# Two passes in the round of bank pairs, a last-folded slice of the keys taken last, and one spread moved ahead

## The diff under test

- Two visits of a new kind, PASS, stand in the list, before key unit 2 and before key unit 4. They do no work and take one place of the round each, both times the pair of banks 4 and 5; every later visit so gets the pair two places on. `visited_last` finds the visit that used a pair last, across a pass.
- The scores add up the slices of the keys in the order 1, 2, 3, 0 and no longer 0, 1, 2, 3. In tile 0 the wait ahead of a bank is split: `bank_folded` (the bank is free, and the slices 1 to 3 are folded) before the bank's first matmul, `heads_folded` (the heads of slice 0) before its last three.
- The spread of WO's maximum (a transpose of a broadcast column, by which all partitions get all partitions' maxima) stands ahead of the first keys' projection, no longer behind it.
- Key unit 28 is no longer staged: its low part is VectorE's and not GpSimd's.
- GpSimd's scaling of the rows of tile 1 stands behind key unit 24 in the list, no longer behind unit 26, so ahead of its work on unit 25.
- Twelve transposes that only keep TensorE running ahead of tile 0's attention (`keep_running(12)`) are gone.

```diff
--- before.py
+++ after.py
@@ -340,13 +340,13 @@
         VALUES = B * FOURS
         ROUND = [0, 4, 6, 2]
         STAGED_VALUES = [3, 6, 9, 12, 14]
-        STAGED_KEYS = [3, 7, 11, 15, 19, 23, 25, 28]
+        STAGED_KEYS = [3, 7, 11, 15, 19, 23, 25]
         V_PIECES = [(0, 2), (2, 4), (4, 8)]
         V_GROUPS = [(0, 2), (2, 4), (4, 6), (6, 7), (7, 8)]
-        PROJECT, REMAINDER, VALUE, SPREAD, TURN, KEY = range(6)
+        PROJECT, REMAINDER, VALUE, SPREAD, TURN, KEY, PASS = range(7)
         VISITS = [(PROJECT, 0), (PROJECT, 1), (PROJECT, 2), (REMAINDER, 0), (VALUE, 0), (PROJECT, 3), (REMAINDER, 1), (VALUE, 1),
                   (SPREAD, 0), (TURN, 0), (REMAINDER, 2), (VALUE, 2), (REMAINDER, 3), (KEY, 0), (KEY, 1), (VALUE, 3), (TURN, 1),
-                  (KEY, 2), (KEY, 3), (VALUE, 4), (KEY, 4), (KEY, 5), (VALUE, 5), (TURN, 2), (KEY, 6), (KEY, 7), (VALUE, 6),
+                  (PASS, 0), (KEY, 2), (KEY, 3), (VALUE, 4), (PASS, 1), (KEY, 4), (KEY, 5), (VALUE, 5), (TURN, 2), (KEY, 6), (KEY, 7), (VALUE, 6),
                   (KEY, 8), (KEY, 9), (VALUE, 7), (TURN, 3), (KEY, 10), (KEY, 11), (VALUE, 8), (KEY, 12), (KEY, 13), (VALUE, 9),
                   (KEY, 14), (KEY, 15)]
         for n in range(10, VALUES):
@@ -360,6 +360,13 @@
         def pair_of(kind, n=0):
             return ROUND[place_of(kind, n) % len(ROUND)]
 
+
+        def visited_last(place):
+            last = place - len(ROUND)
+            return visited_last(last) if last >= 0 and VISITS[last][0] == PASS else last
+
+
+        LAST_FOLDED = (1, 2, 3, 0)
 
         def key_unit(v):
             return (1 + v % 2, v // 2) if v < 2 * HP else ((v // HP + 1) % KT, v % HP)
@@ -653,7 +660,7 @@
                     key_split(n)
                 if (kind, n) == (REMAINDER, 1):
                     x_scale(0, 0)
-                if (kind, n) == (KEY, 26):
+                if (kind, n) == (KEY, 24):
                     x_scale(0, 1)
 
             pool.wait_ge(a_done, 2 * UNITS)
@@ -1363,7 +1370,7 @@
 
             def taken_before(place):
 
-                last = place - len(ROUND)
+                last = visited_last(place)
                 if last < 0:
                     if place < len(ROUND) - 1:
                         pe.wait_ge(v_copied, (1, 3, 5)[place])
@@ -1421,13 +1428,16 @@
                                      start=True, stop=True).then_inc(a_done, 1)
 
             for place, (kind, n) in enumerate(VISITS):
+                if kind == PASS:
+                    continue
+                if kind == PROJECT and n == 0:
+                    pe.wait_ge(v_copied, 2)
+                    spread(WO, 2)
                 taken_before(place)
                 if kind == PROJECT:
                     keys_of(2 * n)
                     keys_of(2 * n + 1)
                 if (kind, n) == (PROJECT, 0):
-                    pe.wait_ge(v_copied, 2)
-                    spread(WO, 2)
                     spread(VV, 3)
                 if (kind, n) == (REMAINDER, 0):
                     pe.wait_ge(v_scaled, 3)
@@ -1448,13 +1458,18 @@
                     key_fold(n)
 
 
-            def keys_folded(n):
+            def bank_folded(n):
 
                 taken = max(v for v in range(UNITS) if pair_of(KEY, v) == n // 2 * 2)
+                pe.wait_ge(a_lo, key_highs_after(max(taken, UNITS - HP - 1)))
+                pe.wait_ge(k_stage_lo, key_staged_before(UNITS - HP))
+                pe.wait_ge(k_staged, key_staged_before(taken + 1))
+
+            def heads_folded(n):
+
                 needed = UNITS - HP + (3, 5, 7)[n]
-                pe.wait_ge(a_lo, key_highs_after(max(taken, needed)))
+                pe.wait_ge(a_lo, key_highs_after(needed))
                 pe.wait_ge(k_stage_lo, key_staged_before(needed + 1))
-                pe.wait_ge(k_staged, key_staged_before(max(taken, needed) + 1))
 
             def all_folded():
 
@@ -1467,24 +1482,24 @@
                 turned = xT_place(o, m)
                 for n, (h0, h1) in enumerate(BANKS):
                     if is_tile(o, m, 0):
-                        keys_folded(n)
+                        bank_folded(n)
                     elif is_tile(o, m, 1) and n == 0:
                         all_folded()
                     elif n == 0:
                         pe.wait_ge(exp_done, nth(o, m, HEADS) - HEADS)
                     else:
                         pe.wait_ge(exp_done, nth(o, m, HEADS) - HEADS + BANKS[n - 1][1])
-                    for k in range(KT):
+                    for k in LAST_FOLDED:
+                        if is_tile(o, m, 0) and k == LAST_FOLDED[-1]:
+                            heads_folded(n)
                         mm = split_products(s_bank(m, n), lambda s: turned[:, s, k, :],
-                                            lambda s: a_split[k][:, s, m % B, h0 * J:h1 * J], k == 0, k == KT - 1)
+                                            lambda s: a_split[k][:, s, m % B, h0 * J:h1 * J], k == LAST_FOLDED[0], k == LAST_FOLDED[-1])
                     mm.then_inc(s_done, 1)
 
             def attention(o, m):
 
                 b, turned, early = m % B, probs_place(o, m), turned_early(o, m)
                 turns = 16 if is_tile(o, m, 0) else 32
-                if is_tile(o, m, 0):
-                    keep_running(12)
                 if early:
                     pe.wait_ge(pT_parts[0], turns)
                 else:
```

## What the kernel has to compute

```python
def attention(x, context, Wq, Wk, Wv, Wo, bo):
    q, k, v = split_heads(x @ Wq), split_heads(context @ Wk), split_heads(context @ Wv)
    attn = softmax(einsum('bhid,bhjd->bhij', q, k) * 64 ** -0.5)
    out = einsum('bhij,bhjd->bhid', attn, v)
    return merge_heads(out) @ Wo + bo

def linear(x, W, b, logits, u):
    idx = argmax(log_softmax(logits) - log(-log(u)))
    return x @ W[idx] + b[idx]

x = x + tanh(g_xattn) * attention(layernorm(x), context, Wq, Wk, Wv, Wo, bo)
x = x + tanh(g_ffn) * linear(layernorm(x), W, b, logits, u)
```

## The kernel as it stood

| what | value |
|---|---|
| time, median of 3 runs | 1055.47 us (1053.39 to 1059.3) |
| the profiled execution: time, span | 1055.75 us, 1054.0 us |
| mean granted clock of TensorE | 0.998 |
| TensorE (PE) busy | 1037.3 us, 98% of the span |
| VectorE (DVE) busy | 847.1 us, 80% |
| ScalarE (ACT) busy | 742.5 us, 70% |
| GpSimd (POOL) busy | 436.9 us, 41% |
| chain that ended last | PE 91%, DVE 3%, ACT 3%; the matmuls of line 1309 alone 83% |

### Profiler output for the unedited kernel

One profiled execution on the slowest core, in us unless ns is written; L12 is line 12 of the kernel. 1 busy time (PEld: TensorE's weight loads), 2 busy tenths in 40 slices (PEclk: granted clock), 3 DMA queues, 4 the chain that ended last, 5 costly groups with the idle time before them and its releaser, 6 DMA issues.

```text
span 1054.0 us, 21876 instructions
## 1 busy us (share of the span) xinstructions
PE 1037.3 (98%) x6107; PEld 590.4 (56%) x6107; DVE 847.1 (80%) x1789; ACT 742.5 (70%) x2709; POOL 436.9 (41%) x633
## 2 busy tenths in 40 slices
PE   8998899999999999999999999999999999999998
PEld 6634455555555555555555555555555555555556
DVE  3876988888888887888888887888888887888873
ACT  3587987766776677766776677766776677776770
POOL 0575444444433343444433343444433343444411
PEclk9999999999999999999999999999999999999999
DMA  8423467655566656655576656755576666755564
GB/s 306 101 33 95 97 130 139 133 114 118 128 136 135 135 129 132 139 119 111 126 136 135 135 131 130 140 119 111 124 136 135 135 132 130 141 119 111 123 111 110
DMA packets 381688, 134.38 MB, mean 128 GB/s; under 512 B 360160, under 2 KB 361236, under 8 KB 381588
## 3 DMA queue, kind: packets, MB, share of 16 engines
q1 hardware_dynamic: 381524, 133.43, 59.4%
q0 software_dynamic: 64, 0.00, 0.0%
HBM read 27.21 MB, written 16.78 MB: 42 GB/s over the span
## 4 chain that ended last, share of the span: by engine, by line
PE 91%; DVE 3%; ACT 3%; DMA 1%; POOL 1%; issue 0%; SPq 0%; DVEq 0%; ACTq 0%
PE banks L1309 83%; PE banks L1525 3%; PE banks L1571 1%; PE banks L1339 1%; PE banks L1348 1%; ACT work L841 1%; PE banks L1412 1%; DMA fold_area<-in_L_xattn_Wv 1%; DVE vw_area L1043 1%; PE banks L1401 1%; DMA work<-work 0%; DVE fold_area L1051 0%; POOL vw_area L635 0%; ACT vw_area L794 0%; DVE work L418 0%
## 5 line engine op out<-in xcount | busy, mean ns | idle before, releaser
L841 ACT ACTIVATE work<-banks,red,cst 128x77 f32<-128x77 f32 x1024 | 410.2, 431 | 87.3 <-DVE red L1134 87.0
L1309 PE MATMUL banks<-fold_area,work 128*128 128x462 f16 (+1 forms) x2304 | 412.1, 337 | 3.1 <-DVE fold_area L1051 2.2
L1309 PE MATMUL banks<-vw_area,work 128*128 128x512 f16 x1674 | 371.4, 379 | 2.5 <-DMA work<-work 2.4
L1309 PEld LDWEIGHTS banks<-fold_area,work 128*128 128x128 f16 x2304 | 224.4, 97 | 179.0 <-issue 4.5
L1309 PEld LDWEIGHTS banks<-vw_area,work 128*128 128x128 f16 x1674 | 163.6, 98 | 187.4 <-DMA work<-work 3.2
L418 DVE SCALAR_TENSOR_TENSOR work<-work 128x256 f16<-128x256 f32 (+3 forms) x444 | 240.2, 575 | 4.3 <-ACT work L864 2.1
L841 ACT ACTIVATION_READ_ACCUMULATOR work<-banks,red,cst 128x1 f32 x1024 | 225.2, 220 | 0.0
L1132 DVE TENSOR_REDUCE stats<-banks 128x6 f32<-128x462 f32 (+1 forms) x192 | 112.1, 584 | 108.7 <-PE banks L1309 108.3
L1309 PE MATMUL banks<-work 128*128 128x256 f16 x1260 | 157.2, 272 | 0.0
L1309 PEld LDWEIGHTS banks<-work 128*128 128x128 f16 x1260 | 122.9, 98 | 30.2
L686 POOL TENSOR_TENSOR stats<-stats,cst 128x1 f32<-128x1 f32 x64 | 12.3, 192 | 285.9 <-DVE stats L1168 285.9
(11 more groups left out here) (139 smaller groups left out, 824.3 us busy)
## 6 DMA issues: line engine op xcount, KB each, us to landing
work<-in_x SPq DMA_DIRECT2D x64, 256.0 KB, 2.8
out<-work SPq DMA_DIRECT2D x64, 256.0 KB, 2.2
work<-work SPq DMA_TRANSPOSE x258, 3.0
fold_area<-in_L_xattn_Wo SPq DMA_DIRECT2D x4, 512.0 KB, 9.4
work<-in_L_ffn_W SPq DMA_DIRECT2D x2, 1024.0 KB, 7.0
fold_area<-in_L_xattn_Wq SPq DMA_DIRECT2D x2, 1024.0 KB, 12.9
fold_area<-in_L_xattn_Wk SPq DMA_DIRECT2D x2, 768.0 KB, 12.3
fold_area<-in_L_xattn_Wv SPq DMA_DIRECT2D x2, 384.0 KB, 6.8
```

The costliest lines, as they stand in the source:

```text
L841: nc.scalar.activation(probs_of(h, h + 1), s_bank(m, k)[:, (h - h0) * J:(h - h0 + 1) * J], ACT.Exp, bias=nmx[:, h:h + 1], scale=exp_scale, ...
L1309: mm = nc.tensor.matmul(ps, lhs(l), rhs(r), start=first and n == 0, stop=last and n == 2, skip_group_check=onto)
```

## Expected

Behind the first tenth of the span TensorE is 98% busy, mostly bound by its own matmuls, so the start's gain should last. Terms -1.5 + 1.0 - 2.9 = -3.4 us gave 1052.1 us, range 1048.5 to 1055.8.

## Timing with the edit

About level: a run takes 0.31% less time than it did.

| | before | changed |
|---|---|---|
| time, median of 17 runs each | 1056.25 us | 1053.66 us |
| ratio of the times | | 0.9969, 95% interval 0.9958 to 0.9980 |
| the profiled execution: time, span | 1055.75 us, 1054.0 us | 1056.02 us, 1054.2 us |

The ratio is a gain of 3.3 us, between 2.1 and 4.4 us; one of the 17 runs of the changed kernel took 1355.19 us at a mean granted clock of 0.753, and the ratio leaves it out. The two spans are no measure of the gain, as single executions of either kernel differ by more than that; what can be read from the traces are stretches between two events of the same execution. In the changed kernel's trace the values' projection gave way to the next work 2.7 us later than before (24.20 us against 21.48 us): a load of the context came late and the granted clock was 0.66 at 8 to 12 us. That stands ahead of all that was changed.

The account below looks back on a forecast made before the run.

Parts of the forecast that it names:

- Step 1: At the first fold, WO's spread before six key matmuls fills VectorE's idle 1.67 us: about -1.5 us.
- Step 2: In the fold, visits run with three bank pairs; a value visit waits 1.15 us for an eviction, mostly kept: +1.0 us.
- Step 3: At the first scores, the first bank starts 1.5 us earlier at full clock: -2.9 us, or -1.2 if the clock falls.
- Step 4: Ahead of tile 0's attention, taking out twelve transposes gives nothing, since the softmax binds there.
- Step 5: Before the first scores, VectorE takes one key unit from GpSimd into its 0.72 us idle, so its end stays.
- next claim: At the first softmax, VectorE's low part of the next rows binds; first exponential at about 93.1, before 95.99.
- The rival: First attention's 29 matmuls at half clock, some 6 us more, passes eating the start's gain: about 1060 us; slower 0.06.

## Review

### Why the prediction was right in its total and wrong in its largest term

The prediction was 1052.1 us with a range of 1048.5 to 1055.8, a gain of 3.4 us on the median known then, and "within 0.5%" as the likeliest outcome. Measured were 1053.66 us and a ratio of 0.9969 (0.9958 to 0.9980), a gain of 3.3 us. The total is met partly by luck. The largest term of its sum was only half there at an equal clock. A larger gain from the spread and one at the end of the span that the sum didn't have made up for a part of that, and the measured ratio lies 0.9 us beyond what the traces add up to.

**The main cause is the spread.** With the spread of WO's maximum moved alone, the kernel ran at 0.9978 of the time before (0.9964 to 0.9992), 2.3 us less. With everything changed but the spread, it ran at 0.9992 (0.9980 to 1.0004), which can't be told from no change. In the traces the stretch from the end of the values' projection to the second batch of key matmuls fell from 5.27 to 3.33 us, and TensorE's wait of 1.72 us for VectorE's maximum was gone. With the spread put back into the changed kernel the stretch was 5.25 us and the wait 1.72 us again.

**Step 1, the spread gives 1.5 us by filling VectorE's idle 1.67 us: right, a little small.** It gave 1.94 us in four of the five traces that have it. VectorE takes WO's maximum while TensorE projects the first keys; when the values' maximum is to be spread, both are ready. Part of the gain depends on VectorE being early: in the execution where TensorE got through the values soonest (the changed kernel without the passes), it still waited 0.46 us for VectorE, and the gain was 1.26 us.

**Step 2, the passes cost 1.0 us: the right mechanism, a term too small.** They cost 1.54 us: from the second batch of key matmuls to the last seven key units it took 58.92 us with passes, 57.38 us without. The prediction had looked at one wait, that of value unit 5 (1.06 us in the trace), and let some of it be recovered. There was another before it: key unit 2 waited 0.51 us for the low part of key unit 1. Nothing was recovered: TensorE was busy for 18.8 of the 20 us from 60 to 80 us, and for 19.0 in the trace before.

**Step 3, the first exponential comes 2.9 us earlier and this lasts to the end: the step that failed.** Against the trace before, the stretch from the last seven key units to the first exponential did fall by 3.06 us, from 11.86 to 8.80 us. Half of it is real: TensorE waited 0.67 us instead of 2.19 us ahead of the scores, 1.52 us. The other 1.54 us came from the granted clock, which fell to half in the trace before (0.50 at 92 to 94 us), so that the first matmuls of the scores ran at 1.2 GHz instead of 2.4. The prediction took this for a lasting cost of that wait. It isn't one, for two reasons:

- It does not belong to the wait. With the spread moved alone TensorE waited 2.20 us at the same place, and without the passes 2.08 us, and in both traces the clock held. At a held clock, the time from the second batch of key matmuls to the first exponential is 67.70 us with the spread alone and 67.72 us with the whole change. The 1.5 us that the earlier scores give are the 1.5 us that the passes cost.
- Where it was saved, it was mostly paid later. Of the seven traces with a full clock at the first scores, two kept it at the second attention too (the spread alone, and the change without the passes) and five lost it there. In four of the four traces that have the passes, the clock was full at the first scores and fell at the second attention, behind a wait for the transposed probabilities of 2.5 to 2.6 us: its 27 matmuls took 7.5 to 7.7 us, and 6.0 us before. The kernel before with its wait at the scores filled by 18 transposes kept its clock there too, lost it at the same later place, and took 1.0008 of the time (0.9992 to 1.0024). From the second batch of key matmuls to the scores of tile 3 it took 102.04 us before and 102.24 us in the changed kernel; 0.3 us of the later fall came back at the next attention.

The Trainium skill, on the page "TensorE: Matmul & The Clock Gate", in Part 1 on the clock gate, has the half clock as the default state that activity lifts, and says that the number of matmuls that run slow differs from run to run of the same kernel. Two traces of the changed kernel agree with the second: at 8 to 12 us the granted clock was 0.66 in one and 1.00 in the other. The first fits the falls behind idle time, but the state at the start is not seen, as the clock was 1.00 in the first 4 us of both. Ahead of the first scores, after waits of 2.08 to 2.20 us, it fell in one of three executions, each of another kernel.

**Step 4, the removed transposes give nothing: right.** With them back, the first attention began 10.36 us after the first exponential, 10.31 us without them: they stood in a wait. The ratios, 0.9981 with them and 0.9969 or 0.9976 without, can't be told apart.

**Step 5, the key unit moved from GpSimd to VectorE leaves VectorE's end where it was: right.** VectorE took six low parts in a row in 4.33 us (88.75 to 93.1 us) where it had idled 0.72 us between them before; the last one ended 6.6 us after the start of the last seven key units, and 6.7 us before. The prediction's next claim, that VectorE's low part of the next rows would then bind, missed: VectorE was done with it and waited 0.37 us for TensorE's first bank.

**The rival, that TensorE falls to half clock without the transposes, at 1060 us:** at the first attention the clock held without them (12 matmuls in 2.76 us, as before). It fell at the second, but with the transposes as well, and one such fall costs 1.7 us and not 6.

**What the prediction had at nothing: the end of the span.** The last store of the output landed 2.5 us after its issue in the traces of the kernel before, of the spread alone and of the filled wait, and 2.0 us in the five traces of kernels with the rest of the change. In the three, and only there, an 8 KB packet of the instruction queue was on its way at the same time, and the last of the store's sixteen parts landed 0.5 us behind the other fifteen. So 0.5 us of the gain have nothing to do with the fold. That the packet held up that part is inferred from the times, and which part of the change moved it stays open.

So the sum at an equal clock is -1.94 for the spread, +1.54 for the passes, -1.52 for the earlier scores and -0.5 at the end, -2.4 us in all. Measured were -3.3 us (-4.4 to -2.1) by the ratio, and -2.2 to -2.6 us between executions of equal granted clock (-3.3 in one pair, where the kernel before has one execution of 1057.7 us among four, and the other three lie below 1055.1 us). With everything but the spread, where the sum has -0.5 us, it was 0.8 us less by the ratio (from 2.1 us less to 0.4 us more) and 0.6 us less at an equal clock of 0.998. The sum lies within both intervals; what the ratio has beyond it, some 0.9 us, these runs can't tell from none.

### What to carry to other kernels

When two engines wait for each other in turn (here: a maximum, its spread, the next maximum), move the short step ahead of the long work that stands between them; the idle time of both goes. A round of buffers that leaves one out to bring a wanted one to the front costs what the waits of the round show, at every visit that then runs with one buffer less, so count them all before the gain at the end is booked. And a stretch at half clock in one trace is not a fixed price of the wait before it: look whether another execution has it, and compare stretches at an equal clock. When a remainder is left, line up the two traces by the same event of every tile: here all 0.5 us of it stood in the last 4 us.

### What the runs showed of the hardware

- The clock after a wait of about 2 us is not settled by the wait's length. After 2.19, 2.20 and 2.08 us of idle time ahead of the same matmuls it fell once and held twice; ahead of the second attention it held after 2.40, 2.42 and 2.55 us and fell after 2.53, 2.54, 2.58, 2.61 and 3.38 us.
- One fall there cost 1.5 to 1.7 us (7.48 to 7.69 us against 6.00 us for 27 matmuls of 512 columns; 14.21 us against 12.67 us for 72 of 462 and 308 columns). Executions of the kernel before with a mean granted clock of 0.998 took 1.4 us more than those with 1.000 (1056.2 and 1054.8 us).
- A packet of the instruction queue beside the last store goes with a later end: with it (three traces) the store landed 2.5 us after its issue, without it (five) 2.0 us.
- Even the first 25 us differ between executions of the same kernel: the values' projection of 48 matmuls took 13.0 and 13.5 us in two traces of the changed kernel (granted clock 1.00 and 0.66 at 8 to 12 us).
